# Attention in a fused layer: mixing products with operands exchanged, and probabilities normalised before their split

## The diff under test

The mixing product has its operands exchanged: the latents (64 columns) are now the stationary operand and the turned probabilities stream with 128 columns, so that the result is already turned. Two heads are mixed in one job, into partitions 0 to 63 and 64 to 127 of a work bank, their products alternating. The row sums are applied earlier: VectorE makes 4096 divided by the sum, and both halves of the split are made tile by tile with it. `mixed`, its turn on TensorE, its scaling and the mixing bank are gone; that bank joins the work banks, and the lags are moved.

```diff
--- before.py
+++ after.py
@@ -53,15 +53,14 @@
-LAG_E, MIX = 1, 13
-LAG_H, LAG_L = (4, 5), (6, 7)
-MIXED_TURN, PROJECT = 20, 24
+LAG_E, LAG_I, LAG_H, LAG_L = 1, (4, 5), (5, 6), (6, 7)
+MIX, PROJECT = 17, 21
 LATENT_STEPS, FLIP_STEPS = (9, 17, 25, 33), (21, 29, 37, 41)
 LAG_Q = 2
-TANH_STEP, GATE_STEP, OUT_STEPS = 44, 46, (17, 18)
+TANH_STEP, GATE_STEP, OUT_STEPS = 44, 46, (14, 15)
 STORE_HEAD, GATE_HEAD, TOKENS_HEAD, RESIDUAL_HEAD = 5, 8, 10, 14
 P_SCALE = 2.0 ** 12
@@ -646,7 +645,7 @@
     SPAN = sum(range(1, TILES + 1))
     START = [sum(range(1, t + 1)) for t in range(TILES)]
-    PARTS = slice(0, START[TILES - 1] * P), slice(START[TILES - 1] * P, SPAN * P)
+    PARTS = range(0, TILES - 1), range(TILES - 1, TILES)
     cos, sin = sb("cos", [P, TILES, ROPE]), sb("sin", [P, TILES, ROPE])
     mask = sb("mask", [P, SEQ])
@@ -670,18 +669,18 @@
     probs = sb("probs", [P, 2, SPAN * P])
     sums = sb("sums", [P, 2, TILES])
-    inv_sums = sb("inv_sums", [P, 4, TILES])
+    inv_sums = sb("inv_sums", [P, 2, TILES])
+    scaled_sums = sb("scaled_sums", [P, TILES])
     split = sb("split", [P, 2, 2, SPAN * P], FP16)
     turned = sb("turned", [P, 4, 2 * SPAN, P], FP16)
-    mixed = sb("mixed", [P, 2, TILES, 2 * KV_LORA])
     mt_h = sb("mt_h", [P, 2, SEQ], FP32R)
     mt_l = sb("mt_l", [P, 2, SEQ], FP32R)
     gate = sb("gate", [P, TILES, DIM])
     aside = sb("aside", [P, TILES, DIM])
-    score_bank, out_bank, mix_bank = bank[0:2], bank[2:4], bank[4]
-    WORK = (5, 6, 7)
+    score_bank, out_bank = bank[0:2], bank[2:4]
+    WORK = (4, 5, 6, 7)
     s_rope = sem("rotation_tables_loaded")
     s_mask = sem("mask_made")
...
@@ -736,7 +734,7 @@
         if b > 0:
             timed += [(UNITS * (b - 1) + s, ("latent", b, t)) for t, s in enumerate(LATENT_STEPS)]
             timed += [(UNITS * (b - 1) + s, ("flip", b, t)) for t, s in enumerate(FLIP_STEPS)]
-        timed += [(UNITS * b + 2 * TILES * j + MIXED_TURN, ("mixedT", b, j)) for j in range(PAIRS)]
+        timed += [(UNITS * b + 2 * TILES * j + MIX, ("mix", b, j)) for j in range(PAIRS)]
     timed.sort(key=lambda job: job[0])
     STEPS = UNITS * BATCH + OUT_STEPS[-1] + 1
     at_step = [[] for _ in range(STEPS)]
@@ -838,7 +836,9 @@
                 rows = slice(b * SEQ, (b + 1) * SEQ)
                 for h in range(HEADS):
                     n = HEADS * b + h
-                    sp.wait_ge(s_mix, n + 1)
+                    if n >= 4:
+                        sp.wait_ge(s_work, number["mix", (n - 4) // HEADS, (n - 4) % HEADS // 2] + 1)
                     sp.wait_ge(s_hi, 2 * (n + 1))
                     sp.dma_start_transpose(turned[:, h % 4, 0:SPAN, :], split[:, h % 2, 0, :]) \
                         .then_inc(s_hi_turned[h % 2], 16)
@@ -952,13 +952,15 @@
                                    accum_out=sums[:, h % 2, t:t + 1]).then_inc(s_probs, 1)
                 for n in at_step[s]:
                     take(n)
-                for part, cols in enumerate(PARTS):
+                for part, tiles in enumerate(PARTS):
                     h = head_at(s, LAG_H[part])
                     if h is not None:
-                        act.wait_ge(s_probs, 4 + TILES * h + TILES - 1 + part)
+                        act.wait_ge(s_inv, 2 * h + part + 1)
                         act.wait_ge(s_hi_turned[h % 2], 16 * (h // 2 + 1))
-                        act.activation(split[:, h % 2, 0, cols], probs[:, h % 2, cols], ACT.Copy, scale=P_SCALE) \
-                            .then_inc(s_hi, 1)
+                        for t in tiles:
+                            ins = act.activation(split[:, h % 2, 0, home(t)], probs[:, h % 2, home(t)], ACT.Copy,
+                                                 scale=inv_sums[:, h % 2, t:t + 1])
+                        ins.then_inc(s_hi, 1)
                 if s % UNITS == TANH_STEP:
                     act.wait_ge(s_gate, 16 * (s // UNITS + 1))
                     act.activation(aside[:, :, :], gate[:, :, :], ACT.Tanh, scale=0.5).then_inc(s_tanh, 1)
...
@@ -1019,24 +1021,25 @@
                     for n in at_step[s - LAG_Q]:
                         if jobs[n][0] == "latent":
                             scale_queries(dve, *jobs[n][1:])
-                h = head_at(s, MIX + 1)
-                if h is not None:
-                    dve.wait_ge(s_mix, 4 + h + 1)
-                    dve.wait_ge(s_inv, h + 1)
-                    pair, half = h // 2 % 2, h % 2
-                    dve.tensor_tensor(mixed[:, pair, :, half * KV_LORA:(half + 1) * KV_LORA],
-                                      mix_bank[:, 0:TILES * KV_LORA].rearrange("p (t c) -> p t c", c=KV_LORA),
-                                      inv_sums[:, h % 4, :].unsqueeze(2).to_broadcast([P, TILES, KV_LORA]),
-                                      ALU.mult).then_inc(s_mix_free, 1)
-                for part, cols in enumerate(PARTS):
+                for part, tiles in enumerate(PARTS):
+                    h = head_at(s, LAG_I[part])
+                    if h is not None:
+                        dve.wait_ge(s_probs, 4 + TILES * h + TILES - 1 + part)
+                        of = slice(tiles.start, tiles.stop)
+                        dve.tensor_scalar(scaled_sums[:, of], sums[:, h % 2, of], 1.0 / P_SCALE, None, ALU.mult) \
+                            .then_inc(s_scaled_sums, 1)
+                        dve.wait_ge(s_scaled_sums, 2 * h + part + 1)
+                        dve.reciprocal(inv_sums[:, h % 2, of], scaled_sums[:, of]).then_inc(s_inv, 1)
+                for part, tiles in enumerate(PARTS):
                     h = head_at(s, LAG_L[part])
                     if h is not None:
                         dve.wait_ge(s_hi, 2 * h + part + 1)
                         dve.wait_ge(s_lo_turned[h % 2], 16 * (h // 2 + 1))
-                        if part == 1:
-                            dve.reciprocal(inv_sums[:, h % 4, :], sums[:, h % 2, :]).then_inc(s_inv, 1)
-                        dve.scalar_tensor_tensor(split[:, h % 2, 1, cols], probs[:, h % 2, cols], P_SCALE,
-                                                 split[:, h % 2, 0, cols], ALU.mult, ALU.subtract).then_inc(s_lo, 1)
+                        for t in tiles:
+                            ins = dve.scalar_tensor_tensor(split[:, h % 2, 1, home(t)], probs[:, h % 2, home(t)],
+                                                           inv_sums[:, h % 2, t:t + 1], split[:, h % 2, 0, home(t)],
+                                                           ALU.mult, ALU.subtract)
+                        ins.then_inc(s_lo, 1)
                 if s % UNITS in OUT_STEPS and s >= UNITS:
                     b, half = s // UNITS, OUT_STEPS.index(s % UNITS)
                     dve.wait_ge(s_projected, 2 * (b - 1) + half + 1)
@@ -1089,12 +1092,21 @@
                     for t in range(TILES):
                         ins = pe.transpose(ps[:, t * P:(t + 1) * P], q_tok[:, g % 2, t, j, :], ident[:, :])
                 else:
-                    pe.wait_ge(s_mix_free, 1 + HEADS * b + 2 * at + 2)
+                    first = HEADS * b + 2 * at
+                    for half in range(2):
+                        pe.wait_ge(s_hi_turned[half], 16 + 16 * (first // 2 + 1))
+                        pe.wait_ge(s_lo_turned[half], 16 + 16 * (first // 2 + 1))
                     for t in range(TILES):
-                        ins = pe.transpose(ps[:, t * P:(t + 1) * P], mixed[:, at % 2, t, :], ident[:, :])
+                        for k in range(t + 1):
+                            for i, (part, of) in enumerate(((0, 0), (0, 1), (1, 0))):
+                                for half in range(2):
+                                    ins = pe.matmul(ps[half * KV_LORA:(half + 1) * KV_LORA, t * P:(t + 1) * P],
+                                                    lat[:, b % 2 * TILES + k, of, :],
+                                                    turned[:, (first + half) % 4, part * SPAN + START[t] + k, :],
+                                                    start=(k == 0 and i == 0), stop=(k == t and i == 2))
                 ins.then_inc(s_work, 1)
-            pe.sem_inc(s_mix, 4)
             for n in range(FIRST):
                 make(n)
@@ -1115,7 +1127,7 @@
                 n = project_at(s)
                 if n is not None:
                     b, j = n
-                    pe.wait_ge(*left(number["mixedT", b, j]))
+                    pe.wait_ge(*left(number["mix", b, j]))
                     if j == 0:
                         pe.wait_ge(s_out, 2 * b + 2)
                     for t in range(TILES):
@@ -1126,19 +1138,6 @@
                                     j == 0 and t % 2 == 0, j == PAIRS - 1 and t % 2 == 1)
                         if j == PAIRS - 1 and t % 2 == 1:
                             ins.then_inc(s_projected, 1)
-                h = head_at(s, MIX)
-                if h is not None:
-                    pe.wait_ge(s_hi_turned[h % 2], 16 + 16 * (h // 2 + 1))
```

(15 more changed lines are left out.)

## The program it belongs to

```python
scores = jnp.einsum('bhqd,bhkd->bhqk', q_full, k_full) * SCALING
scores = jnp.where(causal, scores, jnp.finfo(scores.dtype).min)
attn = jax.nn.softmax(scores.astype(jnp.float32), axis=-1).astype(v.dtype)
out = jnp.einsum('bhqk,bhkd->bhqd', attn, v)      # v = latents @ kv_b_w, absorbed into o_w by the kernel
out = out.transpose(0, 2, 1, 3).reshape(B, S, NH * D_V)
return out @ o_w.T
...
x = x + s * g                                      # s: attention, g: silu of the experts
```

## Where the time went without the edit

| | before |
|---|---|
| time, median of 3 runs (lowest to highest) | 1060.46 us (1058.81 to 1063.78) |
| the profiled execution | 1059.8 us, its span 1058.0 us |
| granted TensorE clock, mean | 0.972 of full speed |
| busy: TensorE, its weight loads | 1000.2 us (95%), 891.4 us (84%) |
| busy: VectorE, ScalarE, GpSimd | 892.4 us (84%), 798.8 us (75%), 537.3 us (51%) |
| DMA queue that carries transposes and data | 65.9% of 16 engines |

### One profiled run, no edit

How to read it: one execution, slowest core, us unless ns; L and a number is a source line. 1 busy time by engine, 2 the same in 40 slices (tenths; PEclk the granted TensorE clock), 3 DMA queues, 4 the chain that set the end, 5 groups by cost and what they waited for, 6 DMA issues and landing times.

```text
span 1058.0 us, 27552 instructions
## 1 busy us (share of the span) xinstructions
PE 1000.2 (95%) x9287; PEld 891.4 (84%) x9287; DVE 892.4 (84%) x2387; ACT 798.8 (75%) x2111; POOL 537.3 (51%) x697
## 2 busy tenths in 40 slices
PE   5989999997899999999999999999999999999995
PEld 4758998986679889889888988988898899889875
DVE  4767666665589989999999999999999999999993
ACT  2455555553498888888898888988888888888882
POOL 1310000000388658766875786596678749765420
PEclk9779999999799999999999999999999999999997
DMA  6654654444146975787688769667766876778785
GB/s 172 181 159 162 202 179 152 144 149 158 50 86 109 160 147 107 141 163 137 125 148 164 115 121 176 134 120 141 155 133 128 171 139 107 145 123 142 138 157 111
DMA packets 390742, 149.39 MB, mean 141 GB/s; under 512 B 343776, under 2 KB 380128, under 8 KB 390624
## 3 DMA queue, kind: packets, MB, share of 16 engines
q1 hardware_dynamic: 389712, 147.50, 65.9%
q10 hardware_dynamic: 912, 0.39, 0.1%
HBM read 47.19 MB, written 16.78 MB: 60 GB/s over the span
## 4 chain that ended last, share of the span: by engine, by line
PE 65%; DVE 6%; issue 2%; ACT 1%; POOL 1%; POOLq 0%; DVEq 0%
PE bank L1052 34%; PE bank L1084 13%; PE bank L1138 10%; PE bank L1090 5%; DVE split L1038 3%; PE bank L1094 2%; DVE probs L1010 1%; PE bank L1070 0%; ACT probs L951 0%; PE bank L1073 0%; PE bank L1072 0%; POOL q_tok L787 0%; POOL q_turn L781 0%; ACT split L960 0%; POOL q_turn L782 0%
## 5 line engine op out<-in xcount | busy, mean ns | idle before, releaser
L951 ACT ACTIVATE probs<-probs,neg_max 128x128 f32<-128x128 f32 (+3 forms) x512 | 290.9, 568 | 42.7 <-DVE neg_max L1010 39.7
L1010 DVE CUSTOM_DVE_ANT_0 probs<-bank,mask 128x128 f32<-128x128 f32 (+3 forms) x512 | 248.0, 486 | 48.4 <-PE bank L1052 39.0
L1038 DVE SCALAR_TENSOR_TENSOR split<-probs,split 128x768 f16<-128x768 f32 (+1 forms) x256 | 275.4, 1076 | 0.2 <-ACT split L960 0.2
L1052 PE MATMUL bank<-keyt_h,qt_h 128*128 128x256 f32 (+2 forms) x512 | 193.9, 379 | 15.2 <-DVE neg_max L1010 14.1
L781 POOL TENSOR_TENSOR q_turn<-q_tok,cos 128x256 f32<-128x256 f32 x124 | 119.8, 966 | 152.8 <-ACT q_tok L934 138.6
L960 ACT ACTIVATE split<-probs 128x768 f16<-128x768 f32 (+1 forms) x256 | 189.0, 739 | 0.2 <-DMA turned<-split 0.2
L1052 PE MATMUL bank<-keyt_h,qt_l 128*128 128x256 f32 (+2 forms) x512 | 166.0, 324 | 0.0
L1052 PE MATMUL bank<-keyt_l,qt_h 128*128 128x256 f32 (+2 forms) x512 | 165.2, 323 | 0.0
L1138 PE MATMUL bank<-lat,turned 128*128 128x64 f16 x3840 | 135.4, 194 | 5.1 <-issue 5.1
L1138 PEld LDWEIGHTS bank<-lat,turned 128*128 128x128 f16 x3840 | 120.3, 98 | 11.6 <-issue 5.9
L1052 PEld LDWEIGHTS bank<-keyt_h,qt_h 128*128 128x128 f32 x512 | 96.6, 189 | 33.7 <-DVE neg_max L1010 24.7
(11 more groups left out here) (130 smaller groups left out, 2499.9 us busy)
## 6 DMA issues: line engine op xcount, KB each, us to landing
w_in<-in_L_ffn_w SPq DMA_DIRECT2D x18, 1024.0 KB, 6.5
xs<-xt_scratch SPq DMA_DIRECT2D x16, 512.0 KB, 5.0
x_in<-in_L_attn_hidden_states SPq DMA_DIRECT2D x8, 512.0 KB, 4.5
xt_scratch<-xt_h SPq DMA_DIRECT2D x8, 512.0 KB, 7.1
xt_scratch<-xt_l SPq DMA_DIRECT2D x8, 512.0 KB, 8.2
z_scratch<-z SPq DMA_DIRECT2D x16, 256.0 KB, 7.7
turned<-split SPq DMA_TRANSPOSE x256, 3.5
gate<-z_scratch SPq DMA_DIRECT2D x8, 512.0 KB, 4.7
```

The costliest lines, as they stand in the source:

```text
L951: act.activation(span, span, ACT.Exp, scale=-1.0, bias=neg_max[:, t:t + 1], accum_out=sums[:, h % 2, t:t + 1]).then_inc(s_probs, 1)
L1010: dve.tensor_tensor_reduce(out=probs[:, h % 2, home(t)], in0=score_bank[s % 2][:, 0:N], in1=mask[:, SEQ - N:SEQ], scale=-SCALE, scalar=-NE ...
L1038: dve.scalar_tensor_tensor(split[:, h % 2, 1, cols], probs[:, h % 2, cols], P_SCALE, split[:, h % 2, 0, cols], ALU.mult, ALU.subtract).the ...
L1052: ins = pe.matmul(ps, a, w, start=(first and i == 0), stop=(last and i == 2))
```

## On the chip

The kernel now needs 11.2% more time.

The changed kernel takes 1178.23 us (median of 4 runs, 1176.56 to 1182.52) against 1059.63 us: a ratio of 1.1122, 95% interval 1.1095 to 1.1148. That is 118.6 us lost, 1.85 us for each of the 64 pairs of heads.

The account below looks back on a forecast made before the run. TensorE set the pace before, with VectorE close behind and expected to become the limit. Overlapping halves gave 1045 to 1070 us, halves in turn 1110 to 1125; between them, a small loss: 1066 us, 8 in 10 between 1036 and 1118.

Parts of the forecast that it names:

- two halves side by side: TensorE's turned mixing: 60 products of 128 columns take 1.6 us, a gain of 0.6 us per pair of heads.
- one after the other: TensorE's turned mixing if its halves do not overlap: 60 products take 3.2 us, a loss of 1.0 us per pair.
- some 64 us more: Added time for the whole kernel if TensorE's two halves run in turn, giving 1110 to 1125 us.
- the forecast's 54 ns: Time TensorE was taken to need for each mixing product of 128 columns, against 30 ns for 64 columns.
- VectorE: 0.4 to 0.7 us more per pair: VectorE, per pair: 1.2 us removed, about 1.6 added, so 10.7 becomes 11.1 to 11.4 us of 11.8.
- the 0.1 us of fixed cost for a piece of the low half: VectorE's split: each of four more low-half pieces per pair was charged about 0.1 us of fixed cost.
- ScalarE: four more pieces per pair at about 0.2 us: ScalarE's high half of the split: four more pieces at about 0.2 us, bringing it to 10.8 us per pair.
- So side by side TensorE's gain is mostly eaten: VectorE becomes the limit: Attention stage with TensorE's halves overlapping: VectorE limits and the kernel takes 1045 to 1070 us.
- The mixing comes in one long block, while only two score banks keep VectorE fed.: Attention schedule: a joined mixing block with two score banks, one reason given for 1045 to 1070 us, no size of its own.
- The strongest way to the other side: Halves fully overlap and VectorE's small operations overlap what follows; 0.4 us stays for each of 64 pairs: 1035 us, no chance given.

## Afterwards

### Why the prediction was wrong

The changed kernel took 1178 us; forecast were 1066 us and a range of 1036 to 1118. A loss had a chance of 0.50, but one of about 6 us was forecast and 119 were measured. The main cause is the division of the probabilities before their split. The kernel before with the division alone, its mixing untouched, took 1203.1 us against 1058.5, a ratio of 1.134, though that kernel still did the scaling of the mixed values that the change drops. The rest, point by point:

- *TensorE: two halves side by side, 1.6 us for 60 products, or one after the other, 3.2 us.* Side by side it was, at 1.80 us in the trace, 30 ns a product. TensorE's gain was 0.42 us per pair, where 0.6 was the better of the two cases. The other case was put at "some 64 us more", 1.0 us for each of 64 pairs; that is its distance from the kernel before, while the two cases lie 1.6 us a pair apart, 102 us. It did not arise, and yet the loss was larger. No run shows the forecast's 54 ns for a product of 128 columns; the products of 512 columns, five in 1.17 us, give about 58 (an estimate), and with the halves side by side the 60 came 30 ns apart.
- *VectorE: 0.4 to 0.7 us more per pair.* It was busy 79.2 us more in all (892.4 to 971.6), 1.24 us per pair. This term was undersized. A head's four pieces took 324.8 us in all against 275.4 in two, the small operations 96.7 us by the sum of their rows (34.1 + 19.1 for the scalings, 22.5 + 21.0 for the reciprocals), and 75.4 us went (53.6 for `mixed`, 21.8 for the old reciprocal). No row shows the 0.1 us of fixed cost for a piece of the low half: with a constant scale the shortest pieces of 128, 256, 384 and 512 columns take 279, 411, 544 and 679 ns, which leaves about 0.15 us (an estimate). VectorE's low half also reads its scale from a tile now, which the sum left out: its shortest 128-column piece takes 341 ns, and 279 with a constant. And small operations ran long beside GpSimd's work too: the scaling of the sums takes 148 ns at its shortest and 768 ns at its longest, and GpSimd was at work in all 45 of 256 cases over 200 ns (and in 43 of the 211 shorter ones). The reciprocals, at 162 to 178 ns, never ran long.
- *ScalarE: four more pieces per pair at about 0.2 us.* Its split was busy 261.3 us against 189.0, 1.13 us per pair where 0.8 was forecast. The number missed was that of the scale: read from a tile, a piece takes 407 ns where a constant scale takes 301.
- *"So side by side TensorE's gain is mostly eaten: VectorE becomes the limit", 1045 to 1070 us.* This is the step that failed. It added the work of each engine and held it against the length of a pair. VectorE came out at 11.1 to 11.4 of 11.8 us, so a loss of a few us seemed the most. VectorE did become the longest part of the chain that ended last, 32% of the span and not 6%, but it was not full, and neither was any other engine: between 600 and 1058 us TensorE was busy 395 of 458 us (436 before), VectorE 410 (417 before), ScalarE 389 (386 before). What grew was the waiting between them, along a chain that the sum has no place for: reciprocal on VectorE, high half on ScalarE (1.32 us), low half on VectorE, the copy of the next scores, and only then TensorE's next scores. TensorE's weight loads waited 65.7 us for VectorE in 400 us, against 11.8 before. With a constant scale, no reciprocals and the high half two steps ahead of the low half again, but still tile by tile, the kernel took 1121.1 us; the number of pieces alone is 45 us of that, since the same kernel with two pieces took 1076.3. Reciprocals and scalings computed for nobody brought it to 1141.9, and the last 36 us came with the tile's scale, on both engines, and the waits on it.
- *"The mixing comes in one long block, while only two score banks keep VectorE fed."* Named, but not priced. With the turned mixing alone, placed where the change puts it, the kernel took 1076.3 us, slower than before although TensorE and VectorE had less to do. With the mixing block and the projection one step earlier each, away from the steps that make and turn the latents, it took 1031.3 us. Place alone is 45 us. The latents beside the block are only part of it: a sequence of eight pairs got 6.4 us shorter, 2.2 of them in the stretches where latents had stood beside the block and 4.2 in the others. It does not need the block to be shorter: both kernels have it at 1.79 us.
- *The strongest way to the other side, 1035 us, if the halves run fully side by side and 0.4 us per pair stays.* The forecast side of it, a gain of some 25 us, came near the 28 us that were measured, but in a kernel with the division out and the blocks in other steps, where VectorE has less to do than in the kernel that the forecast was about. That the sizes meet is in part luck. With the division in and only the mixing block moved by a step, the kernel took 1157.6 us.

Left open: how the last 36 us divide between the longer pieces of ScalarE, those of VectorE and the shortened distance from high to low half; whether the 45 us of the pieces are VectorE's or ScalarE's; how much of the seventh pair's 3.9 us (of 14.9 lost in a sequence) is GpSimd's work on the gate, beside which a piece of VectorE takes 2.44 us there and not 0.34; and whether a kernel that keeps the sums out of the split and scales the turned result in another way would hold the 1031 us, as both kernels without the division leave the sums out.

### What to carry to other kernels

Where three engines hand each tile round in step, take the sum of an engine's work for a floor, not a forecast (here VectorE's was put at 11.1 to 11.4 us a pair, and a pair took 13.7): draw the path of one tile through the engines in the new order, and count how many steps of slack each handover has left. A scale that differs by tile cut one instruction into several here, and that alone was 45 us on engines that were not full. When a change joins two blocks into one, look at what else stands in that step, on every engine, and try the steps beside it: moving the same work by one step was worth 45 us. And look at the loss by stage of the schedule: here one pair of eight had a quarter of it.

### What the runs showed of the hardware

- An activation of ScalarE that reads its scale from a tile took 95 to 106 ns longer than one with a constant: 407 and 301 ns for 128 columns, 504 and 408 for 256, 609 and 514 for 384, 729 and 633 for 512.
- An instruction of VectorE that reads its scale from a tile took 55 to 65 ns longer: the shortest pieces of the low half with a tile and with a constant are 341 and 279 ns for 128 columns, 476 and 411 for 256, 609 and 544 for 384, 734 and 679 for 512.
- Three pieces of VectorE's split took 4.30 us and not 1.28 while GpSimd had the gate in hand. The first, begun at 815.08, took 2.44 us of them, and the second began at 817.45, when GpSimd's 2.38 us multiplication begun at 815.00 had just ended. That GpSimd's work is the cause is read from these times alone.
- TensorE's two column halves took 60 products of 128 columns with a new stationary operand each in 1.80 us, 30 ns apart, the same distance as the 64-column products of the kernel before (30 in 0.89 us).
